# Frequency stage: spectra through DRAM, stacked filter products, inverse transform in 32x64 tiles

## The edit

The spectra after `mix` are no longer turned on TensorE: `y1` is stored in DRAM and loaded in the order that the inverse wants, and the inverse of a unit runs two units later. The filter products use one f16 product with three stacked parts of 35 rows each (105 rows); the two forms of the filter (as it is, and turned by i) are on the moving side, written to two halves of the columns. The inverse uses stationary tiles of 32 rows by 64 columns, with real and imaginary parts added up in PSUM. In the constants (not shown) the inverse matrices are laid out for that, and the selection matrix has three copies of the rows.

```diff
-PLAN = [("x", 4), ("t1", 4), ("h", 2), ("t2", 2), ("h", 2), ("t2", 2), ("h", 2), ("inv", 2), ("h", 2), ("inv", 2),
-        ("mix", 4)]
-TAIL = ("t1", "t2", "inv")
+PLAN = [("x", 4), ("h", 16), ("inv", 4), ("mix", 4)]
+LAG = 2
 RING = 7
...
-        y1 = sb("y1", [128, 8, 2, 2, CH])
-        y2 = sb("y2", [128, 16, 2, 2, NALPHA])
-        yt = sb("yt", [128, 16, 2, CH])
-        wf = sb("wf", [128, 2, 16, CH])
-
-        v_mov = [sb(f"v_mov{i}", [KROWS, NF], F16) for i in range(2)]
-        m_sta = [sb(f"m_sta{i}", [KROWS, CH, 128], F16) for i in range(2)]
+        y1 = [sb(f"y1_{i}", [128, 16, 128]) for i in range(2)]
+        yt = [sb(f"yt{i}", [128, 2, 8, 2, CH]) for i in range(2)]
+        wf = [sb(f"wf{i}", [128, 2, 2, 8, CH]) for i in range(2)]
+        v_sum = sb("v_sum", [KS, 2, NF], F16)
+        v_high = sb("v_high", [KS, 2, NF], F16)
+        v_turned = sb("v_turned", [KS, 2, NF], F16)
+        m_high = sb("m_high", [KS, CH * CH // 512, CH, 512 // CH], F16)
+        m_sta = sb("m_sta", [KS, CH, CH], F16)
...
+        y_in = d["y"].rearrange("t s p n -> t p s n")
+        y_out = d["y"].rearrange("t s (j c h i) n -> t h (s j) c (i n)", j=4, c=2, h=2)
...
             def body(u, slot, use):
+                if not known(u, NUNIT - 2, NUNIT - 1):
+                    sp.wait_ge(chunk_ready, chunks_until(u, pos["x", 3]))
+                    after_wait(sp, sp_turn)
+                    load_z(u + 2, slot)
+                for e in range(2):
+                    sp.wait_ge(saved[e], chunks_until(u, pos["mix", 3], e))
+                after_wait(sp, sp_turn)
+                sp.dma_start(y_in[slot], y1[slot][:]).then_inc(y_stored, 16)
+                sp.wait_ge(y_stored, 16 * u + 16)
+                after_wait(sp, sp_turn)
+                for h in range(2):
+                    sp.dma_start(yt[slot][64 * h:64 * h + 64].rearrange("p c i r e -> p c (i r e)"), y_out[slot, h]
+                                 ).then_inc(yt_loaded[slot], 16)
+                sp.dma_start(inv[slot][:].rearrange("p r n -> p (r n)"), d["c_inv"][u]).then_inc(yt_loaded[slot], 16)
...
+            for u in range(4):
+                body(u, u % 2, u // 2 + 1)
             for n in range(len(PREFETCHED)):
                 load_x1(n)
...
+            def filters(u, slot, use):
+                pe.wait_ge(z_loaded[slot], 32 * use)
+                if not is_first(u):
+                    pe.wait_ge(v_saved, V_PARTS * u)
+                nc.tensor.matmul(p_v[0:KS, 0:2 * NF], z_in[slot][:, NIMG * CH:ZCOLS], fwd[slot][:],
+                                 start=True, stop=True).then_inc(v_ready, 1)
...
+            def h_chunk(u, k, bank):
...
+                for i in range(4):
+                    for half, v in enumerate((v_sum, v_turned)):
+                        mm = nc.tensor.matmul(bank[CH * half:CH * half + CH, 128 * i:128 * i + 128], m_sta[:, 4 * k + i, :],
+                                              v[:].rearrange("k r f -> k (r f)"), start=True, stop=True,
+                                              tile_position=(0, CH * half))
+                return mm
...
+            def inverse(u, slot, use):
+                pe.wait_ge(yt_loaded[slot], 48 * (use - 1))
+                for k in range(4):
+                    bank_free(pe, u, pos["inv", k])
+                after_wait(pe, pe_turn)
+                for r in range(2):
+                    for k in range(4):
+                        h, s = divmod(k, 2)
+                        rows = slice(32 * k, 32 * k + 32)
+                        bank = ring[:, pos["inv", k] % RING, :]
+                        for c in range(2):
+                            mm = nc.tensor.matmul(bank[64 * c:64 * c + 64, :], inv[slot][rows, r, :],
+                                                  yt[slot][rows, c, :, r, :], start=(r == 0), stop=(r == 1),
+                                                  tile_position=(32 * k, 64 * c))
+                        if r == 1:
+                            mm.then_inc(chunk_ready, 1)
...
                     elif stage == "h":
-
-                        src = bank.rearrange("p (e f) -> p f e", f=NF)
-                        e8 = slice(8 * k, 8 * k + 8)
-                        copy(hf[:, :, 0, e8], src)
-                        copy(hf[0:CH, :, 1, e8], src[CH:2 * CH], -1.0)
-                        copy(hf[CH:2 * CH, :, 1, e8], src[0:CH]).then_inc(saved[which], 1)
+                        ins = copy(hf[:, :, :, 4 * k:4 * k + 4], bank.rearrange("p (e r f) -> p f r e", r=2, f=NF))
...
+            def split_filters(u):
+                dve.wait_ge(v_ready, u + 1)
+                both = p_v[0:KS, 0:2 * NF].rearrange("k (r f) -> k r f", r=2)
+                nc.vector.tensor_scalar(v_high[:], both, sc[0:KS, V_LOW:V_LOW + 1], None, ALU.mult).then_inc(v_rounded, 1)
+                dve.wait_ge(v_rounded, u + 1)
...
+                nc.vector.scalar_tensor_tensor(v_sum[:], both, scale, v_high[:], ALU.mult, ALU.subtract
+                                               ).then_inc(v_saved, 1)
+                nc.vector.scalar_tensor_tensor(v_turned[:, 0, :], both[:, 1, :], minus, v_high[:, 1, :],
+                                               ALU.mult, ALU.add).then_inc(v_saved, 1)
+                nc.vector.scalar_tensor_tensor(v_turned[:, 1, :], both[:, 0, :], scale, v_high[:, 0, :],
+                                               ALU.mult, ALU.subtract).then_inc(v_saved, 1)
...
-            dve.wait_ge(m_low_zeroed, 3)
             for c in range(M_CHUNKS):
-                dve.wait_ge(m_saved[0], 2 * c + 2)
-                for copy_of in range(2):
-                    dst, src = m_part(1, copy_of, c)
-                    nc.vector.scalar_tensor_tensor(dst, src, sc[KI * copy_of:KI * copy_of + NK, M_SCALE:M_SCALE + 1],
-                                                   m_part(0, copy_of, c)[0], ALU.mult, ALU.subtract
-                                                   ).then_inc(m_saved[1], 1)
+                dve.wait_ge(m_rounded, c + 1)
+                nc.vector.scalar_tensor_tensor(m_sta[:, :, DCH * c:DCH * c + DCH], m_bank(c),
+                                               sc[0:KS, M_SCALE:M_SCALE + 1], m_high[:, c, :, :],
+                                               ALU.mult, ALU.subtract).then_inc(m_saved, 1)
```

More of the change, by code:

```diff
@@ L44 @@
 KROWS = KI + NK
+KS = 3 * NK
 NPAIR = NIMG // 2
 PREFETCHED = (0, 1, NPAIR - 2, NPAIR - 1)
-ZCOLS = NIMG * CH + NK
+ZCOLS = NIMG * CH + KS
 CROWS = 8
@@ L122, in constants @@
     fwd = fwd.reshape(NUNIT, 128, 128)
[L124 to L127, removed]
+    inv = np.broadcast_to(inv.transpose(0, 1, 4, 2, 3, 5)[:, None], (NUNIT, 2, 2, NALPHA, 2, 2, NA))
+    inv = inv.reshape(NUNIT, 128, 2 * 2 * NA)
     center = np.kron(np.eye(2), np.eye(CH) - 1.0 / CH)
@@ L778, in _ @@
                 nc.vector.tensor_tensor(v, v, r, ALU.mult).then_inc(u_done, 1)
-PLAN = [("x", 4), ("t1", 4), ("h", 2), ("t2", 2), ("h", 2), ("t2", 2), ("h", 2), ("inv", 2), ("h", 2), ("inv", 2),
-        ("mix", 4)]
-TAIL = ("t1", "t2", "inv")
+PLAN = [("x", 4), ("h", 16), ("inv", 4), ("mix", 4)]
+LAG = 2
 RING = 7
 def unit_chunks():
-    seen, out = {}, []
+    out = []
     for stage, count in PLAN:
-        for _ in range(count):
-            k = seen.get(stage, 0)
-            seen[stage] = k + 1
+        for k in range(count):
             out.append((stage, k, len(out)))
@@ L799, in chunk_is_there @@
 def chunk_is_there(stage, u):
-    return (u > 0) if stage in TAIL else (u < NUNIT)
+    return (u >= LAG) if stage == "inv" else (u < NUNIT)
 def chunks_until(u, p, engine=None):
@@ L811, in chunks_until, with units @@
     per_unit = sum(1 for _, _, at in plan if engine in (None, at % 2))
-    missing = sum(1 for stage, _, at in plan if stage in TAIL and engine in (None, at % 2))
+    missing = LAG * sum(1 for stage, _, at in plan if stage == "inv" and engine in (None, at % 2))
     return per_unit * u - missing + sum(1 for _, _, at in plan if at <= p and engine in (None, at % 2))
+def units(eng, body):
+    for u in range(4):
+        body(u, u % 2, u // 2 + 1)
+    with eng.Fori(2, NUNIT // 2) as h:
+        body(2 * h, 0, h + 1)
+        body(2 * h + 1, 1, h + 1)
 def mix_frequencies(nc, d, keep):
@@ L847, in mix_frequencies @@
         z_loaded = [sem(f"z_loaded{i}") for i in range(2)]
[L848 to L853, removed]
@@ L854, in mix_frequencies @@
-        m_saved = [sem("m_high_saved"), sem("m_low_saved")]
+        yt_loaded = [sem(f"yt_loaded{i}") for i in range(2)]
+        w_stored = [sem(f"w_stored{i}") for i in range(2)]
+        chunk_ready, v_ready, v_rounded, v_saved, reals_fixed, y_stored = (
+            sem(n) for n in ("chunk_ready", "v_ready", "v_rounded", "v_saved", "reals_fixed", "y_stored"))
+        sp_turn, pool_turn, pe_turn = (sem(n) for n in ("sp_turn", "pool_turn", "pe_turn"))
+        m_ready, m_rounded, m_saved, scaled, scale_step = (
+            sem(n) for n in ("m_ready", "m_rounded", "m_saved", "scaled", "scale_step"))
```

(154 more changed lines are left out.)

128 lines of the change are left out of this document (41 added, 87 removed).

## What the kernel has to compute

```python
x = x + conv(ln_c(x))          # LayerNorm over channels, sign, 3x3 binary conv, batch norm, + residual
t = to_tokens(x)               # (32 images, 3136 tokens, 64 channels)
t = t + ffn(ln_t(t))
x = from_tokens(t)

def ffn(u):                    # four branches, over the first T, T/2, T/4, T/8 tokens
    for i, frac in enumerate((1, 2, 4, 8)):
        ui = u[:, :T // frac]
        # causal convolution by FFT (n = 4096) with K = 16 filters phi, plain and with signs (-1)^t
        Up = irfft(rfft(phi) * rfft(ui))[:, :sl]
        Um = irfft(rfft(phi) * rfft(ui * sgn))[:, :sl] * sgn
        s = sigma ** 0.25
        out  = einsum('btkd,k,kde->bte', Up, s, M_phi_plus[i]) + einsum('btkd,k,kde->bte', Um, s, M_phi_minus[i])
        out += sum(shift(ui, j) @ M_u[i][j] for j in range(3))
        outs.append(pad(out))
    return sum(outs * weights)   # hard Gumbel choice of one branch
```

## Where the time went without the edit

| | |
|---|---|
| median of 3 runs | 1751.94 us (1744.09 to 1775.0) |
| the profiled execution's time, span | 1738.23 us, 1736.6 us |
| TensorE matmul, weight load | 82%, 57% of the span |
| VectorE, ScalarE, GpSimd | 75%, 57%, 34% |
| DMA queues, share of 16 engines | 41.5% (hardware), 12.3% (software) |
| DMA traffic | 248.80 MB, 143 GB/s |

### Its profile

How to read it: one execution, slowest core, us unless ns; L and a number is a source line. 1 busy time by engine, 2 the same in 40 slices (tenths; PEclk the granted TensorE clock), 3 DMA queues, 4 the chain that set the end, 5 groups by cost and what they waited for, 6 DMA issues and landing times. The chain is left out here.

```text
span 1736.6 us, 41546 instructions
## 1 busy us (share of the span) xinstructions
PE 1432.2 (82%) x16001; PEld 985.5 (57%) x16001; DVE 1307.7 (75%) x1818; ACT 991.2 (57%) x1781; POOL 594.8 (34%) x539
## 2 busy tenths in 40 slices
PE   2668888888888888554799999999999999596877
PEld 1334444444444444214688888888888888453444
DVE  4588888888888888867778888888888888453334
ACT  1455656666666666275667766666666767332223
POOL 1247777777777777300011111111110111100000
PEclk9889999999999999677999999999999999898889
DMA  8125555666566665550643434434443444399997
GB/s 150 26 75 123 123 122 132 141 140 142 131 129 132 131 131 94 92 107 18 195 126 107 107 107 108 108 107 110 109 110 106 116 110 109 103 371 365 364 380 276
DMA packets 107388, 248.80 MB, mean 143 GB/s; under 512 B 11205, under 2 KB 85287, under 8 KB 93799
## 3 DMA queue, kind: packets, MB, share of 16 engines
q1 hardware_dynamic: 94806, 189.04, 41.5%
q0 software_dynamic: 12544, 59.25, 12.3%
HBM read 129.20 MB, written 119.06 MB: 143 GB/s over the span
## 5 line engine op out<-in xcount | busy, mean ns | idle before, releaser
L931 POOL DMA_DIRECT2D w_scratch<-wf x128 | 87.5, 691 | 670.9 <-DVE wf L1136 647.2
L1117 ACT ACTIVATE hf<-ring 64x512 f32<-64x512 f32 (+1 forms) x384 | 227.6, 593 | 48.9 <-PE ring L991 41.9
L991 PEld LDWEIGHTS ring<-v_mov,m_sta 99*128 99x128 f16 x6144 | 196.6, 98 | 22.0 <-issue 19.0
L546 PE MATMUL p_conv<-signs_padded,conv_w 128*128 128x448 bf16 x1008 | 198.2, 354 | 11.6 <-ACT conv_y L612 11.6
L991 PE MATMUL ring<-v_mov,m_sta 99*128 99x64 f16 x6144 | 200.3, 193 | 2.7 <-DVE hf L1136 1.5
L650 POOL TENSOR_TENSOR conv_y<-conv_y,x_in 128x448 f32<-128x448 f32 x112 | 180.0, 1622 | 40.4 <-ACT conv_y L612 32.5
L1136 DVE COPY hf<-ring 128x512 f32<-128x512 f32 (+1 forms) x256 | 175.1, 684 | 5.5 <-PE ring L991 0.7
L518 PE MATMUL p_rt<-ident,conv_y 128*98 128x128 f32 x512 | 91.9, 319 | 100.5 <-DVE x_t L731 54.1
L546 PEld LDWEIGHTS p_conv<-signs_padded,conv_w 128*128 128x128 bf16 x1008 | 96.6, 97 | 115.5 <-issue 18.8
L1259 PE MATMUL p_out<-w_in,last_masked 128*98 128x512 f32 x256 | 145.6, 654 | 18.7 <-DMA w_in<-w_scratch 18.7
L518 PEld LDWEIGHTS p_rt<-ident,conv_y 128*98 128x98 f32 x512 | 71.1, 173 | 156.3 <-DVE x_t L731 68.9
(11 more groups left out here) (151 smaller groups left out, 2911.5 us busy)
## 6 DMA issues: line engine op xcount, KB each, us to landing
z_in<-z_scratch SPq DMA_DIRECT2D x32, 1041.5 KB, 7.4
z_scratch<-z_sb SPq DMA_DIRECT2D x16, 2048.0 KB, 17.1
w_scratch<-wf POOLq DMA_DIRECT2D x128, 256.0 KB, 4.9
w_in<-w_scratch SPq DMA_DIRECT2D x16, 2048.0 KB, 11.5
x_in<-in_x SPq DMA_DIRECT2D x16, 1568.0 KB, 10.9
x_scratch<-x_t SPq DMA_DIRECT2D x16, 1568.0 KB
out_dram<-out_sb POOLq DMA_DIRECT2D x16, 1568.0 KB, 13.5
x_in<-x_scratch SPq DMA_DIRECT2D x12, 1568.0 KB
```

What stands on the lines that cost most here:

```text
L546: mm = nc.tensor.matmul(p_conv[:, c % 2, 0:CW], keep["conv_w"][:, t, :], pad[:, rows, t % 3:t % 3 + WID], start=(t == 0), stop=(t == 8))
L931: nc.gpsimd.dma_start(w_units[u, h, s], wf[64 * h:64 * h + 64, s].rearrange("p (q i) e -> p q (i e)", i=2)).then_inc(w_stored, 16)
L991: mm = nc.tensor.matmul(bank[:, NF * i:NF * i + NF], m_sta[m][:, 8 * k + i, :], v_mov[v][:], start=(n == 0), stop=(n == 2))
L1117: return nc.scalar.activation(dst, src, ACT.Copy, scale=scale)
```

## Forecast, written ahead of the run

The prediction took TensorE (97% busy) to bound the old frequency stage and DMA the new one, at 17.5 us a unit. 1745 − 122 (units) − 33 (filter preparation) + 20 (round trip, prefetch) = 1610 us, range 1545 to 1690.

## Timing with the edit

Change in run time: -9.1%.

The changed kernel takes 1589.88 us (median of 4, 1580.61 to 1612.83) against 1748.01 us before: ratio 0.9095, 95% interval 0.8984 to 0.9206. Measured again beside the first experiments on one chip it took 1605.13 us (1603.41 to 1610.07) against 1747.40 us, ratio 0.9187 (0.9159 to 0.9214). The 1612.83 us is a slow run, over 1.5% above the fastest; the second measurement has none.

What follows compares the result with a forecast made beforehand.

Steps and rivals of the forecast that it cites:

- The new chain: Frequency stage, one unit: split and x, 16 filter evacuations, inverse and mix take about 15.5 us if tiles overlap.
- the first term: Frequency stage, one unit: split and x take 4.5 us.
- the second: Frequency stage, one unit: 16 filter evacuations take 5.5 us per engine.
- The overlap of the inverse's tiles: Inverse: 16 matmuls of 512 columns, about 0.98 us each alone, overlap across tiles and cost 2 us.
- The price of the other side: Inverse matmuls one after another: 15.7 us instead of 3.9, unit about 25, kernel about 1830 us; chance slower 0.07.
- DMA sets the period, 17.5 us: Frequency stage: DMA needs about 17 us a unit and sets the period at 17.5 us, saving 122 us.
- the round trip's price: Frequency stage, DMA: storing the spectra and reading them back adds some 8.3 us a unit.
- the prefetch: Frequency stage: the prefetch of x1 on a busier DMA costs about 8 us.
- The preparation of the filter matrices: Before the units: VectorE's 16 scattered writes of about 2.7 us halve in count, no longer scattered; 30 to 35 us saved.
- Costs around it: Around the units: last round trip about 12 us and prefetch of x1 about 8, together 20 us added.
- The last unit's round trip: End of the frequency stage: the last unit's round trip before its inverse costs about 12 us.

Runs made afterwards that it cites:

- the first experiments: Changed kernel repeated 1605.13 us; with the spectra's round trip at one eighth of the bytes 1572.31; with 24 filter copies 1736.40; with full-tile inverse 1618.68.

## Review

### Why the prediction was right, and where a step was wrong

The forecast was 1610 us (1545 to 1690); measured were 1589.9 us against 1748.0 before, and 1605.1 against 1747.4 on another chip.

- **Main cause: the frequency stage's unit fell from 21.31 to 16.09 us**, 159 us over 32 units. Before, TensorE was 97% busy and a unit was the sum of its work: 1.93 us taken off the turns alone shortened the old unit by 2.00. The change takes 4.05 us of turns off TensorE, saves the filters with 16 copies instead of 24, and halves the inverse. With the turns shrunk to 0.89 us in the old kernel a unit took 18.96 us. With the old form of the inverse put back into the new kernel it took 17.10 us against 15.41 undisturbed. With 24 filter saves put back the unit took 20.48 us and the whole 1736.4 us, nearly all of the gain; of those 5.07 us over 15.41, 2.35 are the saves and 2.72 the same TensorE work at a lower granted clock (0.83 over 100 us in place of 1.00). The parts don't add up like separate items: turns and saves have to go together, since VectorE holds TensorE up as soon as only the turns are gone.
- **The new chain: the length right, its terms partly by luck.** The forecast had about 15.5 us for a unit of split and x (4.5), filter saves (5.5), inverse (2) and mix (3.7); these add up to 15.7. With the round trip's bytes cut to an eighth a unit measured 15.41. In it 5.84 us pass from the unit's first matmul to VectorE's first filter save, 4.02 from there to the inverse (which starts before the last saves end), 1.91 to the mix and 3.63 to the next unit. So the first term was 1.3 us too small and the second 1.5 too large, and they cancelled.
- **The overlap of the inverse's tiles: right.** The 32 records of 587 ns pass in 1.98 us, forecast 2, where the old form with full tiles takes 3.67. The Trainium skill, "TensorEngine Tiling (Array Packing)", lists 8 tiles of 32×64 (section Available Configurations) and says that different tiles can run matmuls in parallel (section Key Properties); the trace agrees, 0.062 us a record against 0.46 in full tiles. The forecast took the overlap from the mix's 128 records of 277 ns in 3.70 us. The turns' 16 records of 273 ns also overlap, in 1.91 us without such tiles; what speaks for the tiles is the mix's pace, 0.029 us a record against 0.12. The Trainium skill says on the same page, section PSUM Bottleneck, that copies out of PSUM may limit after a speedup by tiling. The trace agrees in kind: in the unit of 15.41 us TensorE waits for VectorE's filter saves, and with 24 saves in place of 16 the unit took 20.48.
- **The price of the other side did not add up.** For inverse matmuls one after another the forecast had 15.7 us and a unit of about 25; in its own chain that would be 4.5 + 5.5 + 15.7 + 3.7 = 29.4 us, and a time well above its 1830 us. It did not come to that.
- **The step that missed: "DMA sets the period, 17.5 us".** The term that was too large is the round trip's price. The forecast added up 4.8 us for the store of w, 4.0 for the loads and 8.3 for the round trip, taking the rate of the store of w for that of y, about 17 us of 16 engines' time. Measured were 14.5 us: the hardware queue went from 4.0 to 10.4, so the round trip cost 6.4, and the store of w 4.1. That is less than the 15.41 us of the engines' chain. Transfers still set the last 0.68 us of the 16.09. SyncE issues the store of y, waits until it lands and only then issues the loads; over 400 us it waited 235.2 us for these landings and 0.7 us for the engines, and TensorE waited 14.6 us, in 8 units, for the inverse's load. With an eighth of the bytes SyncE waited 173.1 us for the engines and the unit was 15.41 us. Whether fewer bytes or another order of SyncE's waits would win back the 0.68 us is not shown, as that edit shortened both. In all, 159 us were saved in the units where 122 less 8 for the prefetch was forecast.
- **The preparation of the filter matrices: right in kind, too large.** Forecast were 30 to 35 us, measured 23. VectorE's writes fell from 16 of 2.70 us to 8 of 0.75 us, but then TensorE's f32 selection matmuls set the pace, one at 2.03 us in place of 1.10 because its clock stood at half (granted clock 0.50 over 760 to 777 us, the level of 1.2 GHz).
- **Costs around it: a little low.** The last unit's round trip adds 15.8 us before the last stage starts (forecast 12), and the prefetch of x1 stretches one unit by 23.1 us where it was 10.9 (12 more, forecast 8).
- **Not foreseen: the last stage.** It took 257.2 us after the change and 224.0 us in the first trace of before, and this hid that the units had saved more. Most of the 33 us need not come from the change: the unchanged kernel took 244.6 us there in another trace, the kernel before with only its turns shrunk 239.0 and 249.4, and variants of the changed kernel 237 to 256 us. Putting the DRAM tensors back in their old places left 247.6 us. Whether the change adds some 10 us there stays open.
- So a gain in the units 45 us larger than forecast was offset by a preparation 10 us smaller, 4 us more at the end of the units and a last stage 33 us longer than in the first trace. That the sum came within 5 us of the 1605 us is luck: the 45 us are met by 47 the other way.

### What to carry to other kernels

When one engine is 97% busy and the next 84%, time taken from the first pays one for one only until the second holds it up; look for its copies to cut in the same step. A DMA share near full doesn't say by how much DMA sets the period: here a share of 0.95 went with 0.68 us a unit. Look at the engine that issues the transfers as well. When it waits only for its own transfers and never for the engines, its lap is the period, and loads come late from there. Before a stage with unchanged instructions is charged to a change, profile the old kernel twice.

### What the runs showed that was not expected

- A f32 matmul of 4 columns costs 0.12 to 0.15 us a record behind 128x128 weights (192 ns the weight load), and 0.04 to 0.08 us behind 128x4 weights. The 32 records of the turns with 128 columns took 4.05 us, 0.13 us each, so with such weights 4 columns were no cheaper a record than 128.
- Waits cost twice: with 24 filter saves TensorE was busy for 1.58 of 4 us ahead of the inverse, the granted clock then stood at 0.50, and the 32 records of the inverse took 3.72 us instead of 1.98. A single wait did not do that: in the unit of the changed kernel shown above it was 1.83 us, and the inverse still took 1.98.
- The engine that only issues transfers set the last 4% of the period: SyncE waited 9.4 us a unit for its own store to land and in effect never for the engines.
- The f16 write of 512 elements to addresses far apart took 2.53 us on ScalarE and 2.70 us on VectorE (35 rows); contiguous on ScalarE and with 8 neighbours at a time on VectorE it took 0.69 and 0.75 us (105 rows). The order of the read from PSUM changed with it.
- The last stage took 224.0 and 244.6 us in two traces of one program, with transfers of x1 that take from 16 to 26 us to land.
